# First-of-row masks made ahead of the loops, nodes walked from the top, message scatters last

### What is the reference?

```python
row, col = concat([src, arange(n)]), concat([dst, arange(n)])
def mean(f): return segment_sum(f[col], row) / deg[:, None]
x1 = relu(mean(x) @ W1 + b1)
x2 = relu(mean(x1) @ W2 + b2)
y = layernorm(x + concat([x1, x2], -1) @ Wout + bout)
msg = relu(y[src] + edge_attr)                # second layer
agg = segment_sum(msg, dst)
h = relu(((1 + eps) * y + agg) @ V1 + c1)
out = layernorm(y + h @ V2 + c2)
```

### What was edited?

The masks of `src` and `dst` are worked out for all 33 groups at once, right after the indices arrive: TensorE spreads an index row over the partitions into PSUM, and one `scalar_tensor_tensor` with `accum_out` compares, masks and counts. `Y`, `x`, `A2` and `out` are walked from the last node group down. All message scatters stand after all `put_y`, from the last edge group down, and `need_row` is turned round likewise. S is one `tensor_tensor` over 128x1152 instead of three `tensor_scalar`. GpSimd's share of the last scaling begins at node group 90 (76 before).

```diff
-    A2_AT = (8, 13, 18, 22, 26, 29, 30, 31)
-    HELPED = 76
+    HELPED = 90
...
-                    sp.dma_start(xt[g.slot][:, :, :], x4[g.k]).then_inc(xt_in[g.slot], 16)
+                    sp.dma_start(xt[g.slot][:, :, :], x4[FULL - g.k]).then_inc(xt_in[g.slot], 16)
...
-                if s.k:
-                    pool.wait_ge(a2_added, 16 * W * s.k)
+                if s.k < G - 1:
+                    pool.wait_ge(a2_added, 16 * W * (G - 1 - s.k))
...
                 put_y(edge(k))
-                if k in A2_AT:
-                    add_messages(edge(A2_AT.index(k)))
-            for k in range(len(A2_AT), G):
+            for k in reversed(range(G)):
                 add_messages(edge(k))
...
+            def count_earlier(n, k):
+                wait(dve, pM, G * n + k + 1)
+                wait(dve, dCount, G * n + k)
+                for c in range(W):
+                    ins = v.scalar_tensor_tensor(out=junk[c], in0=bank_m(n, k)[:, 0:W * P], scalar=raw[n][:, W * k + c:W * k + c + 1],
+                                                 in1=earlier[:, c, :], op0=ALU.is_equal, op1=ALU.mult,
+                                                 accum_out=rows[n][:, k, c:c + 1])
+                ins.then_inc(dCount, 1)
...
-                for c in range(W):
-                    ins = v.tensor_scalar(S[d.slot][:, c, :], rb[d.slot][:, :], raw[which][:, bass.ds(W * d.k + c, 1)], None,
-                                          ALU.is_equal)
-                ins.then_inc(dS, 1)
+                v.tensor_tensor(S[d.slot][:, :, :], rb[d.slot][:, :].unsqueeze(1).broadcast_to([P, W, W * P]),
+                                raw[which][:, W * d.k:W * (d.k + 1)].unsqueeze(2).broadcast_to([P, W, W * P]),
+                                ALU.is_equal).then_inc(dS, 1)
...
+            for n in range(2):
+                for k in range(G):
+                    count_earlier(n, k)
+                first_rows(n)
+                if n == 0:
+                    write_src_rows()
...
+            def row_to_all(n, k):
+                wait(pe, dCount, max(G * n + k - 1, 0))
+                for c in range(W):
+                    ins = mm(bank_m(n, k)[:, c * P:(c + 1) * P], ident[0:T, W * k + c:W * k + c + 1].broadcast_to([T, P]),
+                             rows_f[n], start=True, stop=True)
+                ins.then_inc(pM, 1)
...
             for k in range(PRE):
                 dense_step(dense(k))
+            pe.wait_ge(dCount, 2 * G)
```

More of the change, by code:

```diff
@@ L214, in gnn @@
         xbe = a0_dst[W]
-        count, masked, row1 = (sb(n, [P, W]) for n in ("count", "masked", "row1"))
-        junk = {0: [V[c][:, :, :].rearrange("p c d -> p (c d)") for c in range(W)],
-                2: [a0_dst[c][:, :, :].rearrange("p c u -> p (c u)")[:, 0:W * P] for c in range(W)]}
+        rows = [V[n][:, 0, 0:T].rearrange("p (g c) -> p g c", c=W) for n in range(2)]
+        junk = [V[2 + c][:, :, :].rearrange("p c d -> p (c d)") for c in range(W)]
         deg, inv = (ring(n, [P, W, 1]) for n in ("deg", "inv"))
@@ L227, in gnn @@
         weight_i, weight = sb("weight_i", [G, 1], I32), sb("weight", [G, 1])
-        least, need_f, need_i = sb("least", [G, 1]), sb("need_f", [P, 1]), sb("need_i", [P, 1], I32)
+        most, need_f, need_i = sb("most", [G, 1]), sb("need_f", [P, 1]), sb("need_i", [P, 1], I32)
         need_row = bounds_i[0:1, :]
@@ L235, in gnn @@
         sd, rs, nm = (ring(n, [P, 4], slots=RD) for n in ("sd", "rs", "nm"))
-        bT, bH1, bH2, bY, bE1, bE2, bU = (bank(n) for n in ("bT", "bH1", "bH2", "bY", "bE1", "bE2", "bU"))
+        bT, bH1, bH2, bY, bE1, bE2, bU, bM = (bank(n) for n in ("bT", "bH1", "bH2", "bY", "bE1", "bE2", "bU", "bM"))
         rb_in, gathered, added, y_put, ea_in = (sems(n) for n in ("rb_in", "gathered", "added", "y_put", "ea_in"))
@@ L242, in gnn @@
         xs_got = sems("xs_got")
-        a2_added, need_out, need_in, groups_in_sb, bounds_ok, dLeast, dReach, pReach, dNeed, dBound = (sem(n) for n in (
-            "a2_added", "need_out", "need_in", "groups_in_sb", "bounds_ok", "dLeast", "dReach", "pReach", "dNeed", "dBound"))
+        a2_added, need_out, need_in, groups_in_sb, bounds_ok, dMost, dReach, pReach, dNeed, dBound = (sem(n) for n in (
+            "a2_added", "need_out", "need_in", "groups_in_sb", "bounds_ok", "dMost", "dReach", "pReach", "dNeed", "dBound"))
         dC, dCe, pC2, dC2, oNd = (sem(n) for n in ("dC", "dCe", "pC2", "dC2", "oNd"))
@@ L253, in gnn @@
             "pT", "p1", "p2", "pY", "aT", "a1", "a2", "aS", "aN", "dX", "dR", "dSt", "dMv", "dRs", "dNm"))
-        (dS, dCount, dMask, dRow, dSi, pU, aU) = (sem(n) for n in (
-            "dS", "dCount", "dMask", "dRow", "dSi", "pU", "aU"))
+        (dS, pM, dCount, dMask, dRow, dSi, pU, aU) = (sem(n) for n in (
+            "dS", "pM", "dCount", "dMask", "dRow", "dSi", "pU", "aU"))
         (dDeg, dInv, dAgg, pTe, aTe, pXe, dPre, aV) = (sem(n) for n in (
@@ L268, in dims @@
         def dims(g):
-            return (LP, LJ) if g.is_any(NG - 1) else (P, 4)
+            return (LP, LJ) if g.is_any(0) else (P, 4)
         def groups_in(slot):
@@ L299, in between, with bank_m @@
             return [dense(PRE + DENSE0 + n) for n in range(MID)]
-        def nth(ph, d):
-            return (G if ph == 2 else 0) + d.k + 1
+        def bank_m(n, k):
+            return (bU, bM)[(G * n + k) % 2]
         def stand_alone(eng):
@@ L329, in load_x @@
             def load_x(g):
-                if g.is_any(ND - 1):
+                if g.is_any(0):
                     sp.dma_start(xt[g.slot][0:LP, 0:LJ, :], x_last).then_inc(xt_in[g.slot], 16)
                 else:
-                    sp.dma_start(xt[g.slot][:, :, :], x4[g.k]).then_inc(xt_in[g.slot], 16)
+                    sp.dma_start(xt[g.slot][:, :, :], x4[FULL - g.k]).then_inc(xt_in[g.slot], 16)
             def store_y(g):
                 wait(sp, dC, g.k + 1)
-                if g.is_any(ND - 1):
+                if g.is_any(0):
                     sp.dma_start(y_last, yd[g.slot][0:LP, 0:LJ, :]).then_inc(y_out[g.slot], 16)
                 else:
-                    sp.dma_start(y4[g.k], yd[g.slot][:, :, :]).then_inc(y_out[g.slot], 16)
+                    sp.dma_start(y4[FULL - g.k], yd[g.slot][:, :, :]).then_inc(y_out[g.slot], 16)
             def next_x(g):
@@ L455, in load_y @@
             def load_y(g):
-                if g.is_any(NG - 1):
+                if g.is_any(0):
                     sp.dma_start(xt[g.slot][0:LP, 0:LJ, :], y_last).then_inc(xt_in[g.slot], 16)
                 else:
-                    sp.dma_start(xt[g.slot][:, :, :], y4[g.k]).then_inc(xt_in[g.slot], 16)
+                    sp.dma_start(xt[g.slot][:, :, :], y4[FULL - g.k]).then_inc(xt_in[g.slot], 16)
             def load_a2(g):
@@ L464, in load_a2 @@
                 sp.wait_ge(a2_added, needed)
-                if g.is_any(NG - 1):
+                if g.is_any(0):
                     sp.dma_start(four[g.slot][0:LP, 0:LJ, :], a2_last).then_inc(xt_in[g.slot], 16)
                 else:
-                    sp.dma_start(four[g.slot][:, :, :], a24[g.k]).then_inc(xt_in[g.slot], 16)
+                    sp.dma_start(four[g.slot][:, :, :], a24[FULL - g.k]).then_inc(xt_in[g.slot], 16)
             def store_out(g):
@@ L475, in store_out @@
                     sp.wait_ge(oNp, g.k - HELPED + 1)
-                if g.is_any(NG - 1):
+                if g.is_any(0):
                     sp.dma_start(out_last, yd[g.slot][0:LP, 0:LJ, :]).then_inc(y_out[g.slot], 16)
                 else:
-                    sp.dma_start(out4[g.k], yd[g.slot][:, :, :]).then_inc(y_out[g.slot], 16)
+                    sp.dma_start(out4[FULL - g.k], yd[g.slot][:, :, :]).then_inc(y_out[g.slot], 16)
             for k in range(RO - 1):
@@ L510, in _ @@
             nc.gpsimd.memset(earlier[:, :, :], 1.0).then_inc(pool_c, 1)
-            nc.gpsimd.iota(bounds_i[:, :], [[4 * P, P]], base=4 * P, channel_multiplier=0).then_inc(bounds_ok, 1)
-            nc.gpsimd.iota(weight_i[:, :], [[0, 1]], base=16 * W, channel_multiplier=16 * W).then_inc(bounds_ok, 1)
+            nc.gpsimd.iota(bounds_i[:, :], [[-4 * P, P]], base=4 * P * FULL, channel_multiplier=0).then_inc(bounds_ok, 1)
+            nc.gpsimd.iota(weight_i[:, :], [[0, 1]], base=16 * W * G, channel_multiplier=-16 * W).then_inc(bounds_ok, 1)
             nc.gpsimd.iota(spare_i[:, :], [[P, W]], base=N, channel_multiplier=1).then_inc(spare_ok, 1)
@@ L555, in sums_ready @@
                 pool.wait_ge(aU, seq(ph, s) + 1)
-                if ph != 1:
-                    pool.wait_ge(dSi, nth(ph, s))
+                if s.k == 0 and ph == 0:
+                    pool.wait_ge(dSi, 1)
+                if s.k == G - 1 and ph == 2:
+                    pool.wait_ge(dSi, 2)
                 stand_alone(pool)
@@ L925, in dense_step, with first_rows, write_src_rows, write_dst_rows @@
                 dense_4(g)
+            def count_earlier(n, k):
[6 more added lines that the diff above has]
```

(51 more changed lines are left out.)

### What does the profiler show before the change?

The page is one execution under the profiler, slowest core; times in us unless marked ns, Lnnn a source line. Parts: engine busy times, 40 slices in busy tenths (PEclk is TensorE's granted clock), DMA queues, the critical chain, the costliest instruction groups (busy, mean ns, idle before and its releaser), DMA issues.

```text
span 1489.9 us, 24957 instructions
## 1 busy us (share of the span) xinstructions
PE 1099.7 (74%) x6919; PEld 868.3 (58%) x6919; DVE 1025.4 (69%) x4295; ACT 791.1 (53%) x1812; POOL 1047.4 (70%) x849
## 2 busy tenths in 40 slices
PE   0500399999985798898985378767767398899997
PEld 0300377777763677676775266556565275577775
DVE  1310299999964576667765489778777277899997
ACT  0300267676754466566663144444344167789986
POOL 6777577888877787777776777888877755445423
PEclk9955699999998899999998598888888689999999
DMA  7999877777667678887778333434432478999996
GB/s 271 414 417 417 299 155 156 157 152 149 145 136 181 160 194 204 220 217 205 197 183 193 74 106 108 107 93 108 109 94 66 106 207 243 265 297 310 307 300 204
DMA packets 216253, 295.09 MB, mean 198 GB/s; under 512 B 24678, under 2 KB 140948, under 8 KB 212532
## 3 DMA queue, kind: packets, MB, share of 16 engines
q1 hardware_dynamic: 155924, 234.03, 46.7%
q0 software_dynamic: 60192, 59.46, 24.0%
HBM read 136.46 MB, written 156.94 MB: 197 GB/s over the span
## 4 chain that ended last, share of the span: by engine, by line
POOL 42%; issue 19%; DMA 17%; DVE 10%; SPq 7%; PE 3%; ACT 1%; POOLq 0%; DVEq 0%
POOL sums_a_a L566 18%; DMA sums_a_a<-U,to_a 9%; POOL x_dst L550 6%; SPq L352 6%; POOL table_y L625 5%; POOL sums_a L575 5%; POOL x_src L534 4%; POOL a_dst L542 4%; DMA xt<-in_x 3%; DVE st L866 3%; DVE yd L857 2%; DMA x_dst<-sums_a 2%; DMA dst_as_float<-V 1%; DVE mv L875 1%; DMA x_dst<-sums_a_a,src_i 1%
## 5 line engine op out<-in xcount | busy, mean ns | idle before, releaser
L566 POOL DMA_INDIRECT sums_a_a<-U,to_a x198 | 330.7, 1670 | 106.0 <-issue 50.6
L670 ACT ACTIVATE yd<-yd,nm,rs 128x128 f32<-128x128 f32 x662 | 273.4, 481 | 0.9 <-DVE nm L888 0.9
L575 POOL DMA_INDIRECT sums_a<-x_src,dst_i x99 | 159.3, 1609 | 124.2 <-DMA sums_a<-x_src,dst_i 101.4
L866 DVE BATCH_NORM_STATS2 st<-yd 128x6 f32<-128x128 f32 (+1 forms) x782 | 167.9, 276 | 0.1
L1211 PE MATMUL bY<-wos,x1T 128*128 128x128 f32 (+1 forms) x782 | 154.5, 280 | 12.8 <-DVE yd L857 11.5
L1233 PEld LDWEIGHTS bU<-V,S 128*128 128x128 f32 x1188 | 147.1, 200 | 25.5 <-ACT V L721 18.4
L1233 PE MATMUL bU<-V,S 128*128 128x128 f32 x1188 | 151.4, 284 | 9.6 <-ACT V L721 9.0
L1211 PEld LDWEIGHTS bY<-wos,x1T 128*128 128x128 f32 (+1 forms) x782 | 125.8, 195 | 48.4 <-issue 47.0
L1211 PE MATMUL bY<-wos,x2T 128*128 128x128 f32 (+1 forms) x782 | 153.9, 279 | 0.0
L550 POOL DMA_INDIRECT x_dst<-sums_a_a,src_i x99 | 126.2, 1275 | 31.8 <-issue 28.0
L1190 PEld LDWEIGHTS bT<-ident,xt 128*128 128x128 f32 x391 | 49.8, 143 | 149.9 <-DMA xt<-in_x 97.9
(11 more groups left out here) (124 smaller groups left out, 2595.4 us busy)
## 6 DMA issues: line engine op xcount, KB each, us to landing
sums_a_a<-x_src SPq DMA_DIRECT2D x28, 1848.0 KB, 50.4
xt<-in_x SPq DMA_DIRECT2D x97, 256.0 KB, 5.0
table_y<-yd SPq DMA_DIRECT2D x97, 256.0 KB, 2.8
xt<-table_y SPq DMA_DIRECT2D x97, 256.0 KB, 3.9
x_dst<-sums_a SPq DMA_DIRECT2D x97, 256.0 KB, 4.0
out<-yd SPq DMA_DIRECT2D x97, 256.0 KB, 3.6
sums_a<-zeros SPq DMA_DIRECT2D x29, 768.0 KB, 6.0
rb<-src_as_float SPq DMA_DIRECT2D x66, 192.0 KB, 4.5
```

Source lines behind the costliest of these rows:

```text
L566: pool.indirect_dma_start(out=C_units, out_offset=rows_of(index, W * s.k + c), in_=UU[s.slot][:, c, :], in_offset=None, compute_op=ALU.add ...
L575: pool.indirect_dma_start(out=A2, out_offset=rows_of(to_a2, W * s.k + c), in_=x_src[:, W * s.k + c, :], in_offset=None, compute_op=ALU.add ...
L670: ins = nc.scalar.activation(y[0:p, q, :], y[0:p, q, :], ACT.Identity, scale=rs[g.slot][0:p, q:q + 1], bias=nm[g.slot][0:p, q:q + 1])
L866: ins = v.bn_stats(st[0:p, q, :], y[0:p, q, :])
```

### How long did it take before?

| what | us |
|---|---|
| median of three runs (lowest, highest) | 1492.21 (1490.57, 1494.2) |
| profiled execution: time, span | 1491.61, 1489.9 |
| busy: PE, DVE, ACT, POOL | 1099.7, 1025.4, 791.1, 1047.4 |
| POOL in 190 to 460 us: 90 scatters L566; 58 gathers L534 | 151.8; 63.4 |
| idle before those: issue; DMA landing; DVE | 23.5 + 17.7; 15.2; 0.3 |
| DVE in 190 to 460 us: L943, 87 products for the count, mean | 549 ns |
| DVE in 190 to 460 us: L933, 90 comparisons for S, mean | 440 ns |
| first scatter of phase 0 starts; POOL idle before it | 177.76; 11.21 |

### What was expected?

GpSimd was taken to bound the kernel: last row write at about 1138 us, 33 serial scatter groups landing near 1446, then about 24 us, a span near 1469 and a time of 1471 us, range 1446 to 1490.

### Faster or slower?

Run time went up by 2.4%.

The changed kernel takes 1528.63 us (1518.22 to 1532.23) against 1491.39 before, medians of four runs each; the ratio over the runs is 1.0236, 95% interval [1.0182, 1.0291]. It is slower by some 37 us, where 20 us less were forecast. The profiled execution has a span of 1524.6 us against 1489.9.

The account below looks back on a forecast made before the run.

Parts of the forecast that it names:

- GpSimd bounds the loops: Where the change acts: GpSimd sets the time; in phase 2 it never rests, its waits for VectorE coming to 5.5 us.
- the single S "saves nearly nothing": Phase 0: one operation for S instead of three comparisons of 440 ns was to save nearly nothing.
- taking the masks out of the loops saves nearly nothing: Phase 0: masks taken off VectorE were to save nearly nothing, being 0.3 us of GpSimd's idle time.
- the row writes were to end 42 us earlier: Phase 2: without seven message groups, 21 scatters of 1.69 + 0.3 us, last row write falls from 1179.92 to about 1138.
- a longer chain of scatters behind them: Behind the row writes: 33 serial groups instead of 25, last landing near 1446 us, paying back most of the 42 us.
- the chain's two paces: Message scatters: 26 edge groups in by about 1390 us, 9.6 us a group before; the last seven at about 7.5 us.
- The sum: From the last row write to the last scatter's landing: 308 us forecast, from about 1138 to near 1446.
- The mask loop under the fill: Before the first scatter at 177.76 us, which waits 11.21 us for TensorE: 198 products of 549 ns, 109 us, counted zero.
- The way that was named to a slower kernel: Message scatters keep 10.2 us a group to the end, 337 us from 1138, plus 24: about 1500 us; slower given 0.09.

### Why was the prediction wrong?

The main cause of the slowdown is the S matrix made by one `tensor_tensor` of 1.34 us: it reads two tensors of SBUF on VectorE, and an issue of an indirect transfer that GpSimd starts during a run of such operations, or just ahead of it, often does not finish before the run is over. Every one of the 27 gathers that took over 2 us in phase 2 of the changed kernel ended 0.83 to 0.87 us after such a run. With S put back to three `tensor_scalar` and everything else as changed, the kernel took 1457.14 us instead of 1528.63; with that S alone put into the kernel before, it took 1532.78 instead of 1486.99. The first pair was timed on two occasions, between which the kernel before moved by 4 us; S by three short `tensor_tensor`, timed on the same occasion as S put back, took 1530.16, so the 71 us are good to a few.

- **That GpSimd bounds the loops was right, and it was the reason why the next step cost so much.** An issue that takes longer moves the end with it.
- **The step that failed: the single S "saves nearly nothing".** It was weighed as VectorE time (three comparisons of about 430 ns against one of 1344) and by GpSimd's waits for VectorE (0.3 us in phase 0, 5.5 in phase 2). That was said of phase 0; in phase 2, where most of the cost fell, S had no term at all. Neither VectorE's time nor the waits show the cost. It sits in the mean of the issuing instruction: 1644 ns for the phase 2 gathers with the two-input S, 1238 without, 99 × 0.406 = 40 us; 1711 and 1653 for the 198 scatters of phases 0 and 1, 11 us; 1108 and 1025, and 1092 and 1028, for 99 gathers each, 14 us. Together that is 66 us, and the last row write came 66 us earlier with the old S (1130.3 for 1196.1 us). (The row writes, too, took 4 us less in all with the old S; GpSimd's idle time was about as much longer.) The other 5 us of the 71 lie behind the last row write, 4 of them in the message scatters.
- **It could have been read before.** The profile of the kernel before has gathers of 0.96 us beside gathers of 2.42 us (60 of the 99 of phase 2 under 1.05 us, 14 over 2 us), the long ones under three two-input operations of VectorE in a row, and a mean of 1275 ns against 964 for the same kind of gather under the fill. "DVE waits are small" was taken for "DVE doesn't matter".
- **That taking the masks out of the loops saves nearly nothing was wrong too, for the same reason.** The old count multiplied S with a constant mask, both in SBUF: three more two-input operations of 549 ns a step in phases 0 and 2. With scatters and node order changed in both kernels and the old S in both, moving the masks took the kernel from 1473.37 to 1457.14 us and the gathers from 1332 to 1238 ns, 9 us for 99; the means of the other transfers of the loops fell by 8 to 26 ns, another 8 us.
- **Without the scatters between them the row writes were to end 42 us earlier, with a longer chain of scatters behind them: right, the first term a little large.** With only node order and scatters changed, the last row write came 36 us earlier (1143.7 for 1179.9 us): without scatters between them, the last row writes wait for VectorE (13.3 us in all, 3.4 before). The last scatter was issued at 1448.6 us instead of 1414.8, and 24.6 us followed it. The time fell by 14 us; most of the gain is paid back, as forecast, by the serial scatters. Of the chain's two paces, seven groups at 7.5 us were assumed for its end; in the changed kernel only the last four came so fast, at 7.3 us, behind 28 at 9.5. The sum held (306 us to the last landing, 308 forecast).
- **The mask loop under the fill costs next to nothing: right.** Its products took 613 ns instead of the 549 assumed, and phase 0's first scatter starts at 179.0 us, 177.8 before. It still waits 11.2 us there, in both kernels for ScalarE's copy of the summed rows, and not for TensorE directly as the prediction had it.
- **The way that was named to a slower kernel (10.2 us a scatter group to the end) did not happen:** the 33 groups took 300 us, 9.1 a group. Its price was also a little high: in the kernel before the scatters at 1302.13 and 1411.01 us are 11 groups apart, 9.9 us each.

The parts from 1486.99 us: order and scatters 14 less, masks 16 less, S 71 more. S costs 46 us in the kernel before and 71 in the changed one. Of these 25 us, 22 are in the gathers of phase 2: S raised their mean by 186 ns in the kernel before and by 406 in the changed one. There 17 gathers start just ahead of the run of two-input operations and take 3.7 us each; with S alone in the kernel before, most long ones start 0.75 us into it and take 2.84. Whether the new order or the moved masks shifted them was not separated.

The Trainium skill, "SBUF — State Buffer", section "Who interferes with whom", says that a VectorE instruction with two SBUF inputs contends with a GpSimd instruction that reads SBUF, since its second input comes through a read port that the two share. The trace agrees in so far as the long issues end 0.83 to 0.87 us after the last two-input operation; the issue takes its row numbers from a tile in SBUF, but no run shows that this is the read that waits. The same section has a probe in which `tensor_tensor` did not stall a DMA, and infers that such an operation takes only the read side of the shared ports while writing descriptors needs the write side. Here it does stall the issue, 3.69 us for 0.97, and the measurement decides.

### What carries over to other kernels?

Where GpSimd issues indirect transfers on the critical path, look at how many tensors VectorE's operations read from SBUF, and not only at their count or time: three `tensor_scalar` of 431 ns beat one `tensor_tensor` of 1344 by 71 us here, and moving the two-input products off the loop gained 16. Look for the cost in the spread of the issuing instruction's own duration, not among its waits. When a change has several parts, time also the one that seems to cost nothing by itself: order, scatters and masks together were a 30 us gain hidden by the single S.

### What was not expected of the hardware?

A run of two-input operations without gaps acts as one hold. The issue that met one ended 0.86 us after it before the change (2.42 us long), 0.86 after (3.69), 0.84 with S put back (2.21) and 0.85 with S cut in three two-input operations (3.83). The issue had started 0.08 us ahead of the run in the changed kernel, and was held all the same. A few ended later: with S put back, 4 of the 12 gathers over 2 us ended 1.1 us after the run.

Not every meeting costs. In the kernel with S put back, seven gathers that started 0.27 or 0.28 us into a run of the same three operations took 1.11 or 1.12 us. This is one of them (timeline):

```profile
1000.31 0.55 DVE L1092 TENSOR_TENSOR a_dst<-x_src,bor 128x384 f32<-128x384 f32 x1
1000.59 1.11 POOL L547 DMA_INDIRECT x_dst<-sums_a_a,src_i  x1 [0.30 <-issue]
1000.78 0.55 DVE L1087 TENSOR_TENSOR x_dst<-x_dst,c2r 128x384 f32<-128x384 f32 x1
1001.25 0.55 DVE L1082 TENSOR_TENSOR pre<-x_dst 128x384 f32<-128x384 f32 x1
```

In the kernel before, five that started 0.20 or 0.21 us into such a run were held, 2.10 to 2.12 us. So a shift of less than 0.1 us can decide; what in the issue does stays open. An operation with one of its two inputs in PSUM does not hold it: under the mask loop of the changed kernel the gathers take 954 ns, 964 before. Instruction groups of the kernel after, 10 to 140 us (POOL) and 10 to 160 us (DVE):

```profile
L524 POOL DMA_INDIRECT x_dst<-in_x,dst_i x99 | 94.4, 954 | 36.5 <-issue 29.9 <-DVE dst_i L840 6.7
...
L929 DVE SCALAR_TENSOR_TENSOR V<-bU,raw,earlier 128x384 f32<-128x384 f32 x99 | 55.8, 613 | 3.7 <-DVE V L929 0.5
L929 DVE SCALAR_TENSOR_TENSOR V<-bM,raw,earlier 128x384 f32<-128x384 f32 x99 | 55.8, 613 | 3.3
```
